# Five state and decay buffers, six row buffers, the sum one step later and z in its own segment, in a Mamba and mixture-of-experts kernel

### What is the reference?

```python
def mamba(x, ...):                       # for each direction; the second one on x reversed
    u, z = split(x @ in_w.T)             # 256 channels each
    u = silu(causal_conv(u, conv_w, 4 taps) + conv_b)
    x_dbl = u @ xproj_w.T                # 8 of rank, 16 of B, 16 of C
    dt = softplus(x_dbl[:, :8] @ dt_w.T + dt_b)
    h_t = exp(dt_t * A) * h_(t-1) + dt_t * B_t * u_t      # 16 states n for each channel
    y_t = sum_n h_t[n] * C_t[n] + D * u_t
    return (y * silu(z)) @ out_w.T

xn = layernorm(x) * gamma + beta
r1 = x + mamba_f(xn) + reverse(mamba_b(reverse(xn)))
x1 = layernorm(x + r1)
weights, experts = softmax(top_2(x1 @ Wg + bg))            # of 8 experts
ffn = sum over the two of weight * ((x1 @ W0 + b0) * silu(x1 @ W1 + b1)) @ W2 + b2
out = layernorm(2 * x1 + ffn)
```

### What does the change do?

The states and the even decays get five places instead of four, the rows six instead of five, and a row is loaded in slot k for step k+4. The sum of step k-3 stands in slot k, in place of k-2, so the gating, the transposes of the gated result (`turn`), the output projection, and the norm and routing behind them stand one slot later. z is projected in slots 4 and 5 of its own segment into the only gate buffer; the two silu calls of a session become two events. To make room, `x1T` lies in `y_back` and `raw` in `x1`, with waits of their own.

```diff
@@ -39,24 +39,26 @@
 DIRS = ("f_", "b_")
-ROWS = 5
+ROWS = 6
+STATES = 5
+DECAYS = 5
 W_RING = 4
...
-FINISH = {2: ("turn", 0), 3: ("turn", 1), 5: ("out", 0)}
-PREPARE = {0: ("u", 0), 1: ("u", 1), 3: ("z", 0), 4: ("z", 1), 8: ("xdbl", 0), 10: ("dt", 0), 11: ("dt", 1)}
-GATE, SESSION, ROWS_OUT, SOFT, SUM, SKIP, ODD = 1, 6, 10, 12, 13, 13, 14
+FINISH = {3: ("turn", 0), 4: ("turn", 1), 6: ("out", 0)}
+PREPARE = {0: ("u", 0), 1: ("u", 1), 4: ("z", 0), 5: ("z", 1), 8: ("xdbl", 0), 10: ("dt", 0), 11: ("dt", 1)}
+GATE, SESSION, ROWS_OUT, SOFT, SUM, SKIP, ODD = 2, 6, 10, 12, 13, 13, 14
 B_TURN, DTU_TURN = 9, 15
-NEXT_TURN = {29: 0, 30: 1, 45: 2, 46: 3}
-ROUTE = {12: ("best", 0), 13: ("comb", 0)}
-ROUTE_TILES = {10: [("x1T", 0), ("x1T", 1)], 11: [("logits", 0)], 13: [("rank", 0)]}
+NEXT_TURN = {29: 0, 30: 1, 54: 2, 55: 3}
+ROUTE = {13: ("best", 0), 14: ("comb", 0)}
+ROUTE_TILES = {11: [("x1T", 0), ("x1T", 1)], 12: [("logits", 0)], 14: [("rank", 0)]}
 WEIGH = {46: 0, 50: 1, 54: 2, 58: 3}
...
 NORMS = {
-    6: [("stats", -1, 1)], 7: [("spread", -1, "mid")], 8: [("root", -1, "mid"), ("newton", -1, "mid")], 9: [("apply", -1, 1)],
+    7: [("stats", -1, 1)], 8: [("spread", -1, "mid")], 9: [("root", -1, "mid"), ("newton", -1, "mid")], 10: [("apply", -1, 1)],
     59: [("stats", 2, 0), ("stats", -2, 2)], 60: [("spread", 0, "ends")], 61: [("root", 0, "ends")],
@@ -73,7 +75,7 @@
 GATHER = spread_out(41, 42, 42, 44, 44, 46, 46, 48, 50, 50, 52, 52, 54, 54, 56, 56)
-SP_EVENTS = {1: ("store", -3), 12: ("res_load", 0), 52: ("xn_load", 2)}
+SP_EVENTS = {1: ("store", -3), 13: ("res_load", 0), 56: ("xn_load", 2)}
 UNIT_STARTS = (36, 41, 47, 52, 57, 63, 68, 73, 79, 84, 89, 95)
@@ -105,6 +107,7 @@
 SCRATCH_TILES = ("u", "z", "xdbl", "dt", "turn", "out", "xnT", "x1T", "logits", "rank", "fold", "g", "h", "bT", "dT", "drv", "mix")
+SILUS = ("silu", "zsilu", "ucsilu")
 BY_VECTOR = ("out", "rank", "h", "mix")
@@ -129,7 +132,7 @@
         name, i = PREPARE[local]
-        tiles.append((name, (seg + 1) // NSEG, (seg + 1) % NSEG, i))
+        tiles.append((name, 0, seg, i) if name == "z" else (name, *following_of(seg), i))
     if local == B_TURN:
@@ -158,7 +161,7 @@
         decays.insert(0 if local == SESSION + 1 else len(decays), ("decay1", *at(k + 1)))
-    events = [("row_load", *at(k + 3))]
+    events = [("row_load", *at(k + 4))]
     if local == N - 1:
@@ -169,7 +172,7 @@
     if local == SESSION:
-        events.append(("zsilu", *following))
+        events += [("zsilu", 0, seg), ("ucsilu", *following)]
     if local == SOFT:
@@ -187,7 +190,7 @@
         events.append(("dtu0", *following))
-    events += [("drive0", *at(k + 1)), ("last", 0, k), ("sum", *at(k - 2))]
+    events += [("drive0", *at(k + 1)), ("last", 0, k), ("sum", *at(k - 3))]
     events += tiles_at(k)
@@ -238,7 +241,7 @@
 TILE_AT = {(e[0], b + e[1], e[2]): n for (b, e), n in TILE_NO.items() if e[0] in ("fold", "g", "h")}
-TILE_AT.update({("mix", b + e[1], e[3]): n for (b, e), n in TILE_NO.items() if e[0] == "mix"})
+TILE_AT.update({(e[0], b + e[1], e[3]): n for (b, e), n in TILE_NO.items() if e[0] in ("mix", "logits", "xnT")})
@@ -280,6 +283,16 @@
     return (q, i - 2) if i > 1 else (q - 1, TILES - 1 - i)
+
+
+def state_of(q, k):
+
+    return (q * STEPS + k) % STATES
+
+
+def decay_of(q, k):
+
+    return (q * STEPS + k) % DECAYS
@@ -364,20 +377,20 @@
         uc = sb("uc", [P, NH, CH])
-        gate = sb("gate", [P, 2, CB, DI])
+        gate = sb("gate", [P, CB, DI])
         x_dbl = sb("x_dbl", [XR, CH])
...
         du = sb("du", [P, NH, CH])
-        decay0 = sb("decay0", [P, 4, CH])
+        decay0 = sb("decay0", [P, DECAYS, CH])
         rows_bc = sb("rows_bc", [P, ROWS, 2, CH])
...
         drive_turned = sb("drive_turned", [P, 2, CB, P])
-        state = sb("state", [P, 4, NH, CH])
+        state = sb("state", [P, STATES, NH, CH])
         last = sb("last", [P, N, NH])
@@ -410,7 +423,7 @@
         bias = sb("bias", [ROWS3, RING, BIAS], BF16)
-        raw = sb("raw", [E * HB, BIAS])
+        raw = x1[0:E * HB, 0, 0:BIAS // P, :].rearrange("p i d -> p (i d)")
         cut = sb("cut", [E * HB, 3, BIAS], BF16)
@@ -418,7 +431,7 @@
         y_back = sb("y_back", [P, 2 * BLK, D])
-        x1T = sb("x1T", [P, L])
+        x1T = y_back[:, 0:BLK, :].rearrange("p i d -> p (i d)")
@@ -651,7 +664,7 @@
                     for h in range(NH):
-                        mm = pe.matmul(y_acc[:, i, h * P:(h + 1) * P], state[:, k % 4, h, i * P:(i + 1) * P],
+                        mm = pe.matmul(y_acc[:, i, h * P:(h + 1) * P], state[:, state_of(q, k), h, i * P:(i + 1) * P],
                                        ident[:], start=False, stop=(n == N - 1), is_transpose=True,
@@ -679,6 +692,7 @@
                 elif name == "u":
+                    bank_wait(pe, TILE_AT["xnT", q, s])
                     claim()
@@ -708,7 +722,7 @@
                         mm = pe.transpose(bank[:, at * P:(at + 1) * P],
-                                          gate[:, s % 2, j, i * P:(i + 1) * P], (flip if d else ident)[:])
+                                          gate[:, j, i * P:(i + 1) * P], (flip if d else ident)[:])
                 elif name == "out":
@@ -825,8 +839,8 @@
                     act.wait_ge(dt_ready, q * NSEG + s + 1)
-                wait(act, scan_ready, NH * (q * STEPS + k - 4) + 1)
-                act.activation(decay0[:, k % 4, :], dt[:, s % 2, 0, :], ACT.Exp,
+                wait(act, scan_ready, NH * (q * STEPS + k - DECAYS) + 1)
+                act.activation(decay0[:, decay_of(q, k), :], dt[:, s % 2, 0, :], ACT.Exp,
                                scale=a_neg[:, s // NC, 0, n:n + 1]).then_inc(decay0_ready, 1)
@@ -902,7 +916,10 @@
                     left_wait(act, b, ("z", off, s, i))
-                act.activation(gate[:, s % 2], gate[:, s % 2], ACT.Silu)
+                act.activation(gate[:], gate[:], ACT.Silu)
+
+            def u_silu(b, off, s):
+
                 for i in range(2):
@@ -945,7 +962,7 @@
                 elif name == "z":
-                    act.activation(gate[:, s % 2, 2 * i:2 * i + 2, :], bank.rearrange("p (i e) -> p i e", i=2),
+                    act.activation(gate[:, 2 * i:2 * i + 2, :], bank.rearrange("p (i e) -> p i e", i=2),
                                    ACT.Copy).then_inc(left, 1)
@@ -963,6 +980,10 @@
                 elif name == "x1T":
+                    if q == 0:
+                        act.wait_ge(zeroed, 16 * 2)
+                    elif q > 1:
+                        act.wait_ge(scratch_ready, TILE_AT["mix", q - 2, 1] + 1)
                     act.activation(x1T[:, i * CH:(i + 1) * CH], bank, ACT.Copy).then_inc(left, 1)
@@ -1031,11 +1052,10 @@
                         silu(b + off, *arg)
-                        if follower[0] != "zsilu" and b < B:
-                            exp_ln_tables()
                     elif name == "zsilu":
                         z_silu(b, off, *arg)
-                        exp_ln_tables()
+                    elif name == "ucsilu":
+                        u_silu(b, off, *arg)
                     elif name == "soft":
@@ -1047,6 +1067,8 @@
                         evacuate(b - back, b + off, tile)
+                    if name in SILUS and follower[0] not in SILUS and b < B:
+                        exp_ln_tables()
                 if b == 0:
@@ -1082,7 +1104,7 @@
                 row_wait(pool, q, k)
-                pool.tensor_tensor(state[:, k % 4], state[:, k % 4],
+                pool.tensor_tensor(state[:, state_of(q, k)], state[:, state_of(q, k)],
                                    rows_bc[:, row(q, k), 1:2, :].to_broadcast([P, NH, CH]),
@@ -1158,6 +1180,8 @@
                         pool.wait_ge(y_stored[i], 16 * (UNITS // 2) * (q + 1))
+                    if q + 1 < B:
+                        pool.wait_ge(scratch_ready, TILE_AT["logits", q + 1, 0] + 1)
                 at = j % 2 * BLK + j // 2
@@ -1237,13 +1261,13 @@
                 if h == 0:
-                    wait(dve, summed, q * STEPS + k - 3)
+                    wait(dve, summed, q * STEPS + k - STATES + 1)
                     if s % NC:
...
                     dve.wait_ge(decay0_ready, q * STEPS + k + 1)
-                    decay, drive = decay0[:, k % 4, :], drive0[:]
+                    decay, drive = decay0[:, decay_of(q, k), :], drive0[:]
                 elif n in PLAIN:
@@ -1254,7 +1278,7 @@
                     decay, drive = turned_decay[:, nth % 2, :], scratch[:, TILE_NO[MADE["drv", q, k]] % BANKS, :]
-                dve.tensor_tensor_scan(state[:, k % 4, h, :], decay, drive, last[:, n, h:h + 1] if s % NC else 0.0,
+                dve.tensor_tensor_scan(state[:, state_of(q, k), h, :], decay, drive, last[:, n, h:h + 1] if s % NC else 0.0,
                                        ALU.mult, ALU.add).then_inc(scan_ready, 1)
@@ -1262,7 +1286,7 @@
                     dve.wait_ge(scan_ready, NH * (q * STEPS + k + 1))
```

(6 more changed lines are left out.)

### What does the profiler show before the change?

One profiled execution on the slowest core, in us unless ns is written; L12 is line 12 of the kernel. 1 busy time (PEld: TensorE's weight loads), 2 busy tenths in 40 slices (PEclk: granted clock), 3 DMA queues, 4 the chain that ended last, 5 costly groups with the idle time before them and its releaser, 6 DMA issues. The chain is left out here.

```text
span 2616.3 us, 41617 instructions
## 1 busy us (share of the span) xinstructions
PE 2155.8 (82%) x12906; PEld 1596.8 (61%) x12906; DVE 1882.6 (72%) x2557; ACT 1946.2 (74%) x3638; POOL 1971.9 (75%) x1394
## 2 busy tenths in 40 slices
PE   3777667988889888889888888888888898788994
PEld 1555545666666666567666566666665666667763
DVE  2999987778777787787877787777777778775211
ACT  4888766887787878888778878778778877776342
POOL 2999889777978778886878768787788868795312
PEclk8889787998999989989899889999889988999897
DMA  4444435656566656566556655665566665665662
GB/s 144 154 156 167 133 131 198 199 190 187 186 208 204 186 190 193 183 209 190 183 188 205 186 186 176 211 205 180 188 202 192 198 189 176 200 199 175 199 199 70
DMA packets 325644, 478.42 MB, mean 183 GB/s; under 512 B 32024, under 2 KB 207408, under 8 KB 325424
## 3 DMA queue, kind: packets, MB, share of 16 engines
q1 hardware_dynamic: 317232, 458.97, 55.2%
q0 software_dynamic: 8192, 16.79, 2.0%
HBM read 445.82 MB, written 29.83 MB: 182 GB/s over the span
## 5 line engine op out<-in xcount | busy, mean ns | idle before, releaser
L1085 POOL TENSOR_TENSOR state<-state,rows_bc 128x1024 f32<-128x1024 f32 x512 | 1204.6, 2359 | 171.2 <-DVE last L1265 148.8
L654 PE MATMUL y_acc<-ident,state 128*128 128x128 f32 x4096 | 589.9, 291 | 187.5 <-POOL state L1085 187.4
L654 PEld LDWEIGHTS y_acc<-ident,state 128*128 128x128 f32 x4096 | 499.8, 151 | 240.0 <-POOL state L1085 219.0
L1257 DVE TENSOR_TENSOR_SCAN state<-decay,last,drive 128x512 f32<-128x512 f32 x400 | 501.0, 1274 | 103.1 <-ACT decay L841 39.9
L1257 DVE TENSOR_TENSOR_SCAN state<-decay,drive 128x512 f32<-128x512 f32 x400 | 477.3, 1215 | 72.1 <-ACT decay L841 55.8
L1074 POOL TENSOR_TENSOR drive<-dtu,rows_bc 128x512 f32<-128x512 f32 x288 | 367.6, 1277 | 95.5 <-DMA rows_bc<-bc_rows 92.6
L793 PE MATMUL scratch<-xsT,w 128*128 128x128 f32 x2704 | 413.4, 299 | 0.0
L793 PEld LDWEIGHTS scratch<-xsT,w 128*128 128x128 f32 x2704 | 347.0, 201 | 92.7 <-issue 92.7
L829 ACT ACTIVATE decay<-dt,a_neg 128x512 f32<-128x512 f32 x512 | 361.9, 713 | 18.0 <-POOL dt L1092 17.4
L1234 DVE TENSOR_TENSOR drive<-dtu,rows_bc 128x512 f32<-128x512 f32 x512 | 349.2, 682 | 4.4 <-DMA rows_bc<-bc_rows 1.4
L1279 DVE TENSOR_TENSOR hg<-scratch,g_act 128x512 f32<-128x512 f32 x184 | 125.6, 683 | 242.0 <-PE scratch L793 226.3
(11 more groups left out here) (153 smaller groups left out, 2992.7 us busy)
## 6 DMA issues: line engine op xcount, KB each, us to landing
rows_bc<-bc_rows SPq DMA_DIRECT2D x512, 512.0 KB, 4.3
w<-in_W SPq DMA_DIRECT2D x522, 256.0 KB
xs<-x_sorted SPq DMA_DIRECT2D x184, 64.0 KB, 3.9
y_sorted<-ys SPq DMA_DIRECT2D x88, 128.0 KB, 3.7
rows_bc<-in_W SPq DMA_DIRECT2D x30, 256.0 KB
xn<-in_x SPq DMA_DIRECT2D x8, 512.0 KB, 6.8
res<-in_x SPq DMA_DIRECT2D x8, 512.0 KB, 6.3
out<-x SPq DMA_DIRECT2D x8, 512.0 KB, 5.2
```

Source lines behind the costliest of these rows:

```text
L654: mm = pe.matmul(y_acc[:, i, h * P:(h + 1) * P], state[:, k % 4, h, i * P:(i + 1) * P], ident[:], start=False, stop=(n == N - 1), is_trans ...
L1085: pool.tensor_tensor(state[:, k % 4], state[:, k % 4], rows_bc[:, row(q, k), 1:2, :].to_broadcast([P, NH, CH]), ALU.mult).then_inc(product ...
L1257: dve.tensor_tensor_scan(state[:, k % 4, h, :], decay, drive, last[:, n, h:h + 1] if s % NC else 0.0, ALU.mult, ALU.add).then_inc(scan_rea ...
```

### How long did it take before?

| quantity | value |
|---|---|
| time before, median of 3 runs | 2621.19 us (2609.75 to 2621.7) |
| the profiled execution's own time | 2617.99 us |
| its span in the trace | 2616.3 us |
| TensorE matmul busy | 2155.8 us (82%) |
| TensorE weight load busy | 1596.8 us (61%) |
| VectorE busy | 1882.6 us (72%) |
| ScalarE busy | 1946.2 us (74%) |
| GpSimd busy | 1971.9 us (75%) |
| mean granted TensorE clock | 0.899 |

### What did the forecast say?

The prediction saw no full engine, but waits around a loop of scan, product and sum. Of two overlapping waits, about 103 and 112 us, it counted half of one, about 50 us, giving 2570 us (2515 to 2625).

### Faster or slower?

The kernel now needs 2.0% more time.

The kernel became slower: 2668.69 us (2663.12 to 2674.12, 4 runs) against 2615.47 us (2607.66 to 2621.7, 4 runs), a ratio of 1.0197 with a 95% interval of 1.0173 to 1.0221. That is 53 us more, where about 50 us less was forecast. The loss is clear of the noise; whether it is a little less or a little more than 2% the interval leaves open.

What follows compares the result with a forecast made beforehand.

Steps and rivals of the forecast that it cites:

- The change adds almost no arithmetic and takes none away.: Over the whole kernel: engine work stays nearly as it is, and the change only loosens two links between engines.
- The wait of TensorE for products goes: 103 us.: At the sum on TensorE: asking for a product made one step earlier removes 55.6 us per 1300, about 103 over 2400.
- The wait of GpSimd for rows goes: 112 us.: At GpSimd's row loads: fetching one step further ahead removes 60.6 us of waiting per 1300, about 112 over the kernel.
- The wait of GpSimd for the scan stays.: In the step loop: GpSimd's waiting for VectorE's scan, 87.7 us in the stretch of 1300 us, remains.
- I count half of one of them, about 50 us.: Over the step loop: the two removed waits overlap and partly come back elsewhere, so the gain is about 50 us.
- The rival, the gating behind two u tiles, 83 us.: At segment ends: last sum behind both u tiles, 2.6 us lost in each of 32 segments, about 2675 us; slower, 0.12.

### Why was the prediction wrong?

The prediction was 2570 us (2515 to 2625), faster; the kernel took 2668.69 us against 2615.47 us, slower by 2.0%. Below, step k is the k-th of the 64 scans of a sequence, and slot k the part of the list of events in which it stands.

**The main cause.** The sum of a step moved one slot later, and with it the norm and the routing of the sequence before. With only this norm and routing moved one slot later, the old kernel took 2670.01 us against 2612.08 us, a ratio of 1.0210; the change as a whole has 1.0197. With the norm and routing moved back in the changed kernel, it took 2625.26 us (1.0046). In its old slot the choice of the best two experts on VectorE fell into a stretch in which VectorE waited for TensorE and GpSimd did nothing: 3.4 us, nearly free. In the new slot it stands between the last work of step 13 and the scan of step 14, and beside running GpSimd multiplications: 7.05 us, all of it ahead of the scan. The holding of three small instructions while GpSimd ran is 3.65 us of these; no run separates it from the new place ahead of the scan. Steps 12 to 16 of a sequence went from 33.4 to 42.8 us, nearly as much as the whole sequence grew (306.9 to 316.7 us). With the choice and ranks alone moved, the old kernel took 2656.42 us against 2617.38 us, 39 us or two thirds of these 58 us by the run times; by the traces it is 29.7 of 55.9 us in steps 12 to 16 of the second to eighth sequence, about half. The rest, about 15 us by the run times, came when the transposes of x1, the logits and the norm moved too. In the changed kernel TensorE waits there 5.46 us for a bank that ScalarE clears only after its table loads (31.0 us in all; 28.4 us in the old kernel with norm and routing late, none with the choice alone late):

```profile
1241.48 0.28 PE L785 MATMUL scratch<-bias,wide 12*128 12x128 bf16 x1 [5.46 <-ACT dt L973]
1241.70 2.08 PE L788 MATMUL scratch<-w,hg 128*128 128x128 f32 x8
```

and comes back at half the clock (windows; the clock is the column behind the engines, a share of 2.4 GHz):

```profile
1236.00:1241.00 5.00, 0.02 (x1) 0.00 (x0) 3.06 (x4) 4.96 (x6) 3.61 (x2) 0.52 0.60 221
1241.50:1247.00 5.50, 5.50 (x27) 5.04 (x28) 0.00 (x0) 1.45 (x4) 0.00 (x0) 0.55 0.40 118
```

In the 5 us from 1236 us TensorE does almost nothing; in the next 5.5 us it is granted 0.55, nearly its lower level of 1.2 GHz, and its eight matmuls take 2.08 us instead of 1.16. How much of the rest is this gap and how much the slower matmuls was not separated.

**"The change adds almost no arithmetic and takes none away."** True, and the busy times nearly agree, but it was read as if moving work by a slot were free. This step failed: the prediction put the later norm and routing, and the later transposes of the next input, at nothing, and they cost 58 and 28 us when each was moved alone in the old kernel. The kernel has slots in which an engine idles whatever it does and slots in which it is awaited, and the prediction never asked into which of them each moved event fell.

**The wait of TensorE for products goes: 103 us.** It went, from 187.4 to 30.3 us over the span, 157 us; the term of 103 us carried the rate of one stretch over to the whole. **The wait of GpSimd for rows goes: 112 us.** It went, from 92.6 to 2.5 us. So both waits went as forecast, but little time went with them. **The wait of GpSimd for the scan stays.** It grew, from 167.9 to 263.2 us.

**"I count half of one of them, about 50 us."** This was the mis-sized term. With the deeper buffers and the moved z kept but the sum and its followers put back, the kernel took 2639.95 us, a ratio of 1.0101, just as the old kernel with only the late transposes of the next input (2640.49 us, 1.0101): by this comparison the end of the wait for rows, together with the deeper buffers and the moved z, was worth nothing that shows. The late sum with its later gating was worth about 15 us, 2639.95 less 2625.26 us, where 50 us were counted. The other waits took up the slack: TensorE's for a bank that a scan reads went from 9.7 to 93.9 us, its wait for dt*u from 7.7 to 84.7 us. The sum had been only the first place at which TensorE was stopped.

**A second cause the prediction did not name.** Since z of the last segment is now projected in its own segment, the transposes of the next input were moved from slots 45 and 46 to 54 and 55, next to ScalarE's silu session. Moved alone in the old kernel, they cost 28 us (2640.49 against 2612.08 us; 17 to 36 us by the interval): TensorE waited up to 5.60 us there for a bank, 32.4 us in all.

**The rival, the gating behind two u tiles, 83 us.** As a loss it does not show. VectorE's wait ahead of the gating is 99.5 us after and 83.2 us before, but with the gating one step later steps 2 and 3 together took 10.6 instead of 14.3 us in the first segment and 11.2 instead of 14.1 us in the third, against 11.6 instead of 10.6 us and 14.5 instead of 12.9 us in the second and fourth, 4 us less in a sequence. One cost of the late sum the rival did not name: the first step of the fourth segment took 8.0 instead of 5.3 us, and 5.0 us with the sum put back; its cause was not followed up. The side the rival named, slower, was right, and its time, 2675 us, was near, but by luck: what it described was not the reason.

The pieces do not add up exactly: 58 and 28 us lost and 15 us gained make 71 us, and 53 us were measured, as each piece moves the waits of the others. Steps 12 to 16 of the changed kernel with the norm and routing back still took 5 us more than before; TensorE's granted clock was 0.50 there for 15 us, against 0.77 before, and 16 matmuls took 3.58 us instead of 1.95 us. What brought the clock down was not tested.

The lengthened instructions fit a rule of the Trainium skill, page "SBUF — State Buffer", section "Who interferes with whom": a VectorE instruction with two SBUF inputs contends with a GpSimd instruction that reads SBUF, and the one that comes second is blocked fully, not slowed. By that rule, the trace agrees: an instruction of 224 ns took 2.12 us and ended 0.08 us after the GpSimd multiplication beside it, and the reductions with one input kept 220 ns.

### What carries over to other kernels?

In a schedule by slots where all engines walk one list, moving an event by one slot is a change of its own: look in the timeline at what the engine did in the old slot (waiting, so the event was nearly free) and in the new one (awaited, so it costs in full, once in every round). Slack that removes a wait between two engines in such a ring can just move the wait to the next link, as here, where TensorE's wait for products fell by 157 us and the late sum gained about 15 us; before counting on it, look for the next resource that the freed engine asks for. A chain of many small two-operand VectorE instructions on SBUF belongs where GpSimd is idle.

### What did the runs show of the hardware?

- VectorE instructions of 128x64 elements with two SBUF operands, 224 ns alone, took up to 2.12 us beside GpSimd multiplications, and the three that were held lengthened the choice from 3.4 to 7.05 us in the second to seventh sequence. Reductions (220 ns) in the same chain were not lengthened, nor was the scan of 128x512 elements, one of whose two inputs lies in PSUM: 1216 ns on average after and 1215 ns before in its commonest form. In the changed kernel 758 of the 1024 scans began while a GpSimd TENSOR_TENSOR ran, and none took over 1.29 us.
- TensorE came back from a gap of 5.46 us at a granted clock of 0.55 for the next 5.5 us, and eight matmuls took 2.08 us, where eight of the same kind take 1.16 us at full clock; in the window from 1247 us on it had 1.00 again.
